# Attention and expert layer, one core: VectorE, GpSimd and ScalarE work moved between slots, and one matmul four steps later

## The chip, the cores and the metric

The kernel runs on one core of a Trainium2 chip. The metric is the time of one execution on the device in microseconds, the median of several runs.

## The reference

The input x has 32 tiles of 128 rows and 1024 columns; a context of the same size gives keys and values. Biases are left out of this sketch.

```
x = x + attention(layernorm(x), ctx) @ Wo      # 32 query heads, 8 key/value heads of 32, softmax over 128 keys
h = layernorm(x)
gate = softmax over the 16 largest of 64 router scores (h @ Wr.T @ keys.T), zero elsewhere
x = x + 2 * ((h @ A.T) * gate, each gate over 8 columns) @ B.T
```

All products are held to float32 accuracy: each operand is split into a high and a low half of 16 bits, and a product is three matmuls (high times high, high times low, low times high). To split keys and values, the kernel scales them by a power of two from their largest magnitude over the whole tile.

## The kernel before

An iteration works on five tiles at once, each in another stage: `n` (normalise x, split it and the context of the next tile), `a` (queries, keys and values), `b` (scores, softmax, first heads times values), `c` (last heads, output projection W0 and W1, first residual, second normalisation) and `d` (router, A, B, second residual). There are 36 iterations, -1 to 34; those from 4 to 29 are a loop on every engine, the others are written out, and in -1 to 2 the weights are split too. Every engine has its own instruction stream in program order, and semaphores join them. An instruction that waits holds up all that follows it on its engine.

TensorE goes through 56 steps in an iteration, eight slots of seven. A step is one eighth of a projection: KV in steps 0 to 7, A 8 to 15, Q0 16 to 23, W0 24 to 31, W1 32 to 39, B 40 to 47, Q1 48 to 55. At the first step of slot g it also computes the scores of head group g (line 608), and at the fifth the product of probabilities and values (lines 624 to 626) of a group two slots behind. `TURN_AT` puts three more things at fixed steps: "S", the router's scores (lines 592 to 594), at step 9; "m" at step 23; "k", the turned keys (line 504), at step 50.

"m" (line 578) is one matmul with a matrix of ones. It spreads over all partitions the largest magnitudes of keys, values and the next tile's context, which VectorE has put on diagonals (`keys_values`, line 883). What reads its result is `key_low` (lines 891 to 901), which makes the scales; the high halves of the keys (`key_high`, ScalarE, line 1210), of the next context (`context_high`) and of the values wait for the scales.

The streams of the other engines are ordered by slots as well. In VectorE's, `head_max(g)` is the score maximum of slot g (line 834), for which ScalarE's exponentials wait; `head_out(g)` (lines 843 and 848) divides a group's output by its sum and frees the one bank of TensorE's values; `out_low` (line 856) makes the low half of the attention output, after ScalarE's high half; SyncE then turns both by transposing DMAs (line 413), and W0 waits for these. `value_low` (line 912) makes the low half of the values, `top_k` (lines 947 to 959, line 952 the subtraction of the largest score) finds the 16 largest router scores, `norm_apply` (line 815) normalises x, with GpSimd's `norm_rstd` (line 1301) ahead of it; `context_max` (line 780) is the largest magnitude of the next context. GpSimd makes the low halves of the probabilities (`probs_low`, line 1328), of x (line 1353) and of the context, adds the bias to the residual (line 1341), and in `tile_scales` makes the factors of the exponentials. SyncE issues all DMAs, in one order.

Of the kernel before, what the change touches and what calls it, by code (L numbers as in the profile page):

```python
# [64 lines left out]

STEPS = 56
SLOT = STEPS // KV_HEADS
TURN_AT = {9: "S", 23: "m", 50: "k"}


def stages(i):
# [29 lines left out]
def xattn_ffn_kernel(nc, x, ctx_t, wq, bq, wkv, bkv, wo, bo, a, b, wr, keys_t, out):  # L101
    with ExitStack() as stack:
# [204 lines left out]
        def turn_at(i, name):  # L307

            b = bank_of(TURNS, name)
            return b, uses(TURNS[b], i, name)  # L310
# [186 lines left out]
        def _(pe):  # L497
# [72 lines left out]
            def turn_step(i, on, name):  # L570
                stage = next(s for users in TURNS for n, s in users if n == name)
                if stage not in on:
                    return
                if name == "m":
                    b, use = turn_at(i, name)
                    pe.wait_ge(turn_free[b], use)
                    pe.wait_ge(kv_spreaded, on["a"] + 1)
                    pe.matmul(turn[b][:, 0:3 * P], ones16[:, :], kv_spread[:, :, :].rearrange("p s t -> p (s t)"), start=True,
                              stop=True).then_inc(turn_ready[b], 1)
                elif name == "k":  # L580
                    pe.wait_ge(k_hi, on["a"] + 1)
                    pe.wait_ge(k_lo, on["a"] + 1)
                    turn_stack(i, name, k_stack, 0)
                elif name == "S":
                    if at(i, 3):
                        pe.wait_ge(w_lo[WR], 1)
                    pe.wait_ge(x1t_turned, 32 * on["d"] + 32)
                    b, use = turn_at(i, name)
                    pe.wait_ge(turn_free[b], use)
                    dst = turn[b][:, 0:EXPERTS]  # L590
                    for k in range(KT):
                        pe.matmul(dst, x1t_h[:, k, :], wr_hl[:, k, 0:EXPERTS], start=(k == 0), stop=False)
                        pe.matmul(dst, x1t_h[:, k, :], wr_hl[:, k, EXPERTS:2 * EXPERTS], start=False, stop=False)
                        m = pe.matmul(dst, x1t_l[:, k, :], wr_hl[:, k, 0:EXPERTS], start=False, stop=(k == KT - 1))
                    m.then_inc(turn_ready[b], 1)
# [46 lines left out]
                                  stop=True)  # L642
                m.then_inc(fold_ready, 1)

            PEAK_AT = {(1, 1): WR, (1, 8): WO, (1, 29): WA, (2, 8): WB}

            def weight_peak(n):

                at_n = PEAKS.index(n)
                if n == WR:  # L650
                    pe.wait_ge(fold_kept, 1)
                if at_n:
                    pe.wait_ge(w_peak, at_n)
                pe.wait_ge(w_spreaded, at_n + 1)
                pe.matmul(turn[1][:, 3 * P:], ones16[:, :], w_spread[:, :], start=True, stop=True).then_inc(w_max_all, 1)

# [26 lines left out]
        def _(dve):  # L683
# [301 lines left out]
            def iteration(i):  # L985
                on = stages(i)
                a, b, c, d, n = (s in on for s in "abcdn")
                if at(i, FIRST):
                    dve.wait_ge(x_loaded, 16)
                    norm_stats(0, 0, x_in)  # L990
                    first_context()
                head_max(on, 0)
                if b:
                    query(i - 1, on["b"], 1)
                if at(i, 1):
                    weight_scale(WR)
                    weight_spread(WO)
                scale_job(i, 0)
                head_out(i, on, 0)
                weight_job(i, 0)  # L1000
                if at(i, 2):
                    weight_spread(WB)
                head_max(on, 1)
                scale_job(i, 1)
                head_out(i, on, 1)
                if b:
                    value_low(on)
                weight_job(i, 1)
                head_max(on, 2)
                if c:  # L1010
                    out_low(i, on)
                if d:
                    top_k(i, on)
                head_out(i, on, 2)
                if n:
                    norm_apply(0, on["n"], x_in, x_in)
                if a:
                    context_max(i, on)
                    keys_values(i, on)
                if at(i, FIRST):  # L1020
                    for j in range(PAIRS[WKV]):
                        pair_max(WKV, j)
                    weight_spread(WKV)
                    key_value_weights()
                if at(i, 0):
                    pair_max(WO, 0)
                    pair_max(WO, 1)
                if at(i, 1):
                    router_weight()
                weight_job(i, 2)  # L1030
                head_max(on, 3)
                if d:
                    gates(i, on)
                    gated(i, on)
                head_out(i, on, 3)
                if d:
                    gated_low(on)
                if a:
                    query(i, on["a"], 0)
                    key_low(i, on)  # L1040
                scale_job(i, 3)
                weight_job(i, 3)
                if at(i, 1):
                    weight_spread(WA)
                head_max(on, 4)
                if a:
                    key_low_part(on)
                head_out(i, on, 4)
                weight_job(i, 4)
                first_residual(i, on, 0)  # L1050
                head_max(on, 5)
                head_out(i, on, 5)
                weight_job(i, 5)
                first_residual(i, on, 1)
                if c:
                    dve.wait_ge(*emptied(i, "W0"))
                    dve.wait_ge(*emptied(i, "W1"))
                    norm_stats(1, on["c"], x1)
                head_max(on, 6)
                second_residual(i, on, 0)  # L1060
                if c:
                    norm_apply(1, on["c"], x1, x1_norm)
                head_out(i, on, 6)
                if at(i, 0):
                    for j in range(2, 8):
                        pair_max(WO, j)
                weight_job(i, 6)
                head_max(on, 7)
                if c:
                    x1_low(on)  # L1070
                second_residual(i, on, 1)
                head_out(i, on, 7)
                if n and not at(i, FIRST) and (not isinstance(i, int) or i + 2 < TILES):
                    dve.wait_ge(x_loaded, 16 * on["n"] + 32)
                    norm_stats(0, on["n"] + 1, x_in)
                weight_job(i, 7)
                if at(i, 0):
                    fold_router()
                if at(i, FIRST):
                    query_weight()  # L1080
                    dve.wait_ge(x_loaded, 32)
                    norm_stats(0, 1, x_in)
# [5 lines left out]
        def _(act):  # L1088
# [128 lines left out]
            def iteration(i):  # L1217
# [3 lines left out]
                def slot(g):  # L1221
                    exponentials(on, g)
                    probs_high(on, g)
# [14 lines left out]
                weight_job(i, 2)  # L1238
                if d:
                    gate_exponentials(on)  # L1240
                slot(3)
                if d:
                    gated_high(i, on)
                if a:
                    query_high(i, on["a"], 0)
                if n:
                    act.wait_ge(ln_done[0], on["n"] + 1)
                    act.wait_ge(xt_turned, 32 * on["n"])
                    act.activation(xn_h, x_in[:, :], ACT.Copy).then_inc(xn_hi, 1)
                weight_job(i, 3)  # L1250
                if a:
                    key_high(i, on)
                slot(4)
                if n:
                    if a:
                        kb, use = lin_at(i, "KV")
# [21 lines left out]
        def _(pool):  # L1278
# [51 lines left out]
            def iteration(i):  # L1330
                on = stages(i)
                a, b, c, d, n = (s in on for s in "abcdn")
                tile_scales(i, on)
                probs_low(on, 0)
                if at(i, 2):
# [3 lines left out]
                if c:  # L1339
                    pool.wait_ge(res_loaded, 16 * on["c"] + 16)  # L1340
                    pool.tensor_tensor(x_res[:, :], x_res[:, :], bo_all[:, :], ALU.add).then_inc(res_biased, 1)  # L1341
                if n:
                    norm_rstd(0, on["n"])
                for g in range(1, 3):
                    probs_low(on, g)
                if at(i, 2):
                    weight_low(WA, 1, 2)
                probs_low(on, 3)
                if at(i, 2):
                    weight_low(WA, 3, 4)  # L1350
                if n:
                    pool.wait_ge(xn_hi, on["n"] + 1)
                    pool.tensor_tensor(xn_l, x_in[:, :], xn_h, ALU.subtract).then_inc(xn_lo, 1)
                if at(i, 2):
                    weight_low(WA, 5, 6)
                probs_low(on, 4)
# [45 lines left out]
```

## Time and profile before

| | |
|---|---|
| median of 3 runs | 1594.39 us (1593.15 to 1594.95) |
| the profiled execution | 1597.94 us, of them 1596.1 us from the first to the last instruction (the span) |
| TensorE matmul | 1408.5 us busy, 88% of the span |
| VectorE | 1045.1 us, 65% |
| ScalarE | 952.8 us, 60% |
| GpSimd | 585.3 us, 37% |
| TensorE's mean granted clock | 0.964 of full speed |

Busy times are sums over the whole span, the iterations that fill and empty the pipeline included. PE is TensorE's matmul, PEld its weight load, DVE VectorE, ACT ScalarE, POOL GpSimd, SP SyncE. Times in the rows are microseconds from the start of the span.

### The profile page before, as it was taken

Reading aid. Unit: us, or ns where it says so; the run is one execution under the profiler, and the core shown is the slowest. Engines: PE = TensorE matmul, PEld = TensorE weight load, DVE = VectorE, ACT = ScalarE, POOL = GpSimd, SP = SyncE. Lnnn points to the kernel's source line nnn. Section 1 sums busy time; section 2 is a strip of 40 time slices with the busy share of each in tenths; the row PEclk is TensorE's granted clock in tenths of the full one; section 3 lists DMA queues with packets and bytes.
Section 4 is the critical chain, followed back from the end, with each engine's and each line's share of the span. In section 5 each row is a group of like instructions: output and inputs, shape, how many; then the busy total and the mean of one; then the engine's idle time right before and its main releaser. Section 6 shows DMA issues by size and latency. Waiting matters only on the chain.

```text
span 1596.1 us, 43711 instructions
## 1 busy us (share of the span) xinstructions
PE 1408.5 (88%) x15423; PEld 928.1 (58%) x15423; DVE 1045.1 (65%) x2234; ACT 952.8 (60%) x1996; POOL 585.3 (37%) x573
## 2 busy tenths in 40 slices
PE   1645899999999999999999999999999999999765
PEld 0534565666666665666665666566666666666432
DVE  7866566666666776666666676666666677665442
ACT  3356865656666666666666666665657666666520
POOL 1123644343444344334344333433344334343310
PEclk9768899999999999999999999999999999999888
DMA  9434597778877777777877777777787777778642
GB/s 348 168 80 91 119 164 170 176 171 191 191 173 175 163 173 174 180 173 179 194 181 176 169 163 178 172 180 171 187 194 176 172 169 166 178 165 167 142 99 60
DMA packets 578715, 268.03 MB, mean 168 GB/s; under 512 B 515020, under 2 KB 556108, under 8 KB 576877
## 3 DMA queue, kind: packets, MB, share of 16 engines
q1 hardware_dynamic: 578668, 267.43, 71.2%
q8 instruction: 27, 0.44, 0.1%
q14 instruction: 20, 0.16, 0.0%
HBM read 91.17 MB, written 33.55 MB: 78 GB/s over the span
## 4 chain that ended last, share of the span: by engine, by line
PE 68%; DVE 18%; issue 5%; ACT 4%; DMA 2%; POOL 1%; SPq 1%; DVEq 1%; ACTq 0%; POOLq 0%
PE lin L513 47%; PE lin L528 11%; PE scores L608 3%; DVE on_l L856 2%; DVE kv_max L780 2%; ACT wkv_raw L1174 2%; DVE amax L687 2%; DVE kv_max L876 1%; PE pv L625 1%; PE pv L626 1%; DVE kv L873 1%; PE pv L624 1%; DVE k_stack L883 1%; PE turn L504 1%; DVE wo_space L719 1%
## 5 line engine op out<-in xcount | busy, mean ns | idle before, releaser
L1328 POOL TENSOR_TENSOR wkv_raw<-wkv_raw 128x512 f16<-128x512 f32 x256 | 296.6, 1159 | 776.8 <-ACT wkv_raw L1160 776.8
L1174 ACT ACTIVATE wkv_raw<-scores,exp_bias,exp_scale 128x128 f32<-128x128 f32 x1024 | 385.7, 457 | 23.9
L528 PE MATMUL lin<-xt_h,wq_space 128*128 128x128 f16 x4096 | 386.3, 222 | 1.6 <-DVE wq_space L719 1.6
L513 PE MATMUL lin<-wo_space,wkv_raw 128*128 128x512 f16 x1536 | 369.1, 384 | 11.8 <-DMA wkv_raw<-on_l 11.8
L528 PE MATMUL lin<-xt_l,wq_space 128*128 128x128 f16 x2048 | 370.7, 222 | 0.0
L528 PEld LDWEIGHTS lin<-xt_h,wq_space 128*128 128x128 f16 x4096 | 320.7, 99 | 10.9 <-issue 2.0
L1169 ACT ACTIVATE exp_bias<-score_max,exp_minus 128x4 f32<-128x4 f32 x256 | 74.8, 292 | 340.2 <-DVE score_max L834 338.8
L834 DVE TENSOR_REDUCE score_max<-scores 128x4 f32<-128x512 f32 x256 | 175.9, 687 | 118.0 <-PE scores L608 117.3
L513 PEld LDWEIGHTS lin<-wo_space,wkv_raw 128*128 128x128 f16 x1536 | 140.2, 98 | 154.3 <-DMA wkv_raw<-on_l 12.4
L528 PEld LDWEIGHTS lin<-xt_l,wq_space 128*128 128x128 f16 x2048 | 203.2, 99 | 0.0
L513 PE MATMUL lin<-a_space 128*128 128x512 f16 x768 | 189.0, 383 | 9.5 <-DMA a_space<-x_l 8.5
L513 PE MATMUL lin<-b_space 128*128 128x512 f16 x768 | 182.3, 381 | 6.6 <-DMA b_space<-z_l 6.6
L843 DVE RECIPROCAL inv_sum<-pv 128x4 f32<-128x4 f32 x256 | 45.8, 179 | 214.1 <-PE pv L626 212.4
L1160 ACT ACTIVATE wkv_raw<-wkv_raw 128x512 f16<-128x512 f32 x256 | 161.3, 630 | 25.8 <-DMA pt<-wkv_raw 2.7
L624 PE MATMUL pv<-v_parts,pt 128*128 128x33 f16 x1024 | 104.6, 178 | 27.0 <-DMA pt<-wkv_raw 12.1
L513 PEld LDWEIGHTS lin<-b_space 128*128 128x128 f16 x768 | 71.6, 98 | 84.8 <-DMA b_space<-z_l 7.1
L624 PEld LDWEIGHTS pv<-v_parts,pt 128*128 128x128 f16 x1024 | 88.3, 97 | 51.7 <-issue 21.9
L513 PEld LDWEIGHTS lin<-a_space 128*128 128x128 f16 x768 | 69.4, 98 | 80.0 <-DMA a_space<-x_l 10.2
L625 PE MATMUL pv<-v_parts,pt 128*128 128x32 f16 x1024 | 103.7, 178 | 0.0
L626 PE MATMUL pv<-v_parts,pt 128*128 128x33 f16 x1024 | 103.6, 178 | 0.0
L608 PE MATMUL scores<-wkv_raw,qt 96*128 96x128 f16 x1024 | 100.8, 221 | 2.2 <-ACT wkv_raw L1151 1.7
L1341 POOL TENSOR_TENSOR wq_space<-wq_space,bo_all 128x1024 f32<-128x1024 f32 x32 | 76.1, 2379 | 69.8 <-DMA wq_space<-x 69.8
(133 smaller groups left out, 2380.2 us busy)
## 6 DMA issues: line engine op xcount, KB each, us to landing
qt<-q_kept SPq DMA_DIRECT2D x192, 128.0 KB, 2.7
x_in<-x SPq DMA_DIRECT2D x32, 512.0 KB, 3.5
ctx_raw<-ctx_t SPq DMA_DIRECT2D x32, 512.0 KB, 3.8
q_kept<-qf SPq DMA_DIRECT2D x64, 256.0 KB, 2.5
wq_space<-x SPq DMA_DIRECT2D x32, 512.0 KB, 3.8
x_kept<-wo_space SPq DMA_DIRECT2D x32, 512.0 KB, 3.5
out<-x_kept SPq DMA_DIRECT2D x32, 512.0 KB, 2.9
wq_space<-wq SPq DMA_DIRECT2D x4, 1024.0 KB, 15.7
```

Source lines behind the costliest of these rows:

```text
L513: m = pe.matmul(lin[b][:, :], lhs[:, k, :], rhs[:, block, :], start=(k == 0 and n == 0), stop=(k == last and n == 2))
L528: m = pe.matmul(dst, w[:, KT * h + n, e * P:(e + 1) * P], t[:, n, :], start=False, stop=(n == KT - 1 and p == 2))
L608: m = pe.matmul(scores[g % 2][:, j * P:(j + 1) * P], qt[:, j, g, :], kt[:, g, :], start=True, stop=True)
L624: pe.matmul(dst[:, 0:DH + 1], pt[:, par, j, :], v_parts[:, head, 0:DH + 1], start=True, stop=False)
L625: pe.matmul(dst[:, 0:DH], pt[:, par, j, :], v_parts[:, head, DH + 1:2 * DH + 1], start=False, stop=False)
L626: m = pe.matmul(dst[:, 0:DH + 1], pt[:, par, GROUP + j, :], v_parts[:, head, 0:DH + 1], start=False, stop=True)
L834: dve.tensor_reduce(score_max[:, par, :], heads, AX_X, ALU.max).then_inc(s_maxed, 1)
L1160: act.activation(p_h[par], probs[:, par, :], ACT.Copy).then_inc(p_hi, 1)
L1169: act.activation(exp_bias[:, g % 2, :], score_max[:, g % 2, :], ACT.Copy, scale=exp_minus[:, 0:1]).then_inc(s_biased, 1)
L1174: e = act.activation(probs[:, g % 2, head], scores[g % 2][:, head], ACT.Exp, bias=exp_bias[:, g % 2, j:j + 1], scale=exp_scale[:, 0:1])
L1328: pool.tensor_tensor(p_l[par], probs[:, par, :], p_h[par], ALU.subtract).then_inc(p_lo, 1)
L1341: pool.tensor_tensor(x_res[:, :], x_res[:, :], bo_all[:, :], ALU.add).then_inc(res_biased, 1)
```

## The change

On TensorE, m goes from step 23 to step 27. On VectorE, `norm_apply` goes from slot 2 to slot 0, ahead of `head_out(0)`; `context_max` and `top_k` go from slot 2 to slot 1, ahead of `head_out(1)`; `key_low` goes from ahead of `head_max(4)` to behind it, and `key_low_part` behind `head_out(4)`. On ScalarE, the high half of x goes from behind the exponentials of slot 3 to ahead of them, and `key_high` behind those of slot 4. On GpSimd, `norm_rstd` goes to the head of the iteration, and the low half of x ahead of `probs_low(3)`. In the first iterations m and the matmuls of the weights' maxima, which write the same bank, get waits for each other's readers, and one of these matmuls goes from step 29 to step 40.

```diff
--- before.py
+++ after.py
@@ -65,7 +65,7 @@
 
 STEPS = 56
 SLOT = STEPS // KV_HEADS
-TURN_AT = {9: "S", 23: "m", 50: "k"}
+TURN_AT = {9: "S", 27: "m", 50: "k"}
 
 
 def stages(i):
@@ -572,6 +572,8 @@
                 if stage not in on:
                     return
                 if name == "m":
+                    if isinstance(i, int) and i < 3:
+                        pe.wait_ge(w_peak, (3, 5, 7)[i])
                     b, use = turn_at(i, name)
                     pe.wait_ge(turn_free[b], use)
                     pe.wait_ge(kv_spreaded, on["a"] + 1)
@@ -642,7 +644,7 @@
                                   stop=True)
                 m.then_inc(fold_ready, 1)
 
-            PEAK_AT = {(1, 1): WR, (1, 8): WO, (1, 29): WA, (2, 8): WB}
+            PEAK_AT = {(1, 1): WR, (1, 8): WO, (1, 40): WA, (2, 8): WB}
 
             def weight_peak(n):
 
@@ -651,6 +653,10 @@
                     pe.wait_ge(fold_kept, 1)
                 if at_n:
                     pe.wait_ge(w_peak, at_n)
+                if n in (WR, WO, WB):
+                    pe.wait_ge(*turned(0 if n in (WR, WO) else 1, "m"))
+                if n == WA:
+                    pe.wait_ge(*turned(1, "m"))
                 pe.wait_ge(w_spreaded, at_n + 1)
                 pe.matmul(turn[1][:, 3 * P:], ones16[:, :], w_spread[:, :], start=True, stop=True).then_inc(w_max_all, 1)
 
@@ -996,12 +1002,18 @@
                     weight_scale(WR)
                     weight_spread(WO)
                 scale_job(i, 0)
+                if n:
+                    norm_apply(0, on["n"], x_in, x_in)
                 head_out(i, on, 0)
                 weight_job(i, 0)
                 if at(i, 2):
                     weight_spread(WB)
                 head_max(on, 1)
                 scale_job(i, 1)
+                if a:
+                    context_max(i, on)
+                if d:
+                    top_k(i, on)
                 head_out(i, on, 1)
                 if b:
                     value_low(on)
@@ -1009,13 +1021,8 @@
                 head_max(on, 2)
                 if c:
                     out_low(i, on)
-                if d:
-                    top_k(i, on)
                 head_out(i, on, 2)
-                if n:
-                    norm_apply(0, on["n"], x_in, x_in)
                 if a:
-                    context_max(i, on)
                     keys_values(i, on)
                 if at(i, FIRST):
                     for j in range(PAIRS[WKV]):
@@ -1037,15 +1044,16 @@
                     gated_low(on)
                 if a:
                     query(i, on["a"], 0)
-                    key_low(i, on)
                 scale_job(i, 3)
                 weight_job(i, 3)
                 if at(i, 1):
                     weight_spread(WA)
                 head_max(on, 4)
                 if a:
+                    key_low(i, on)
+                head_out(i, on, 4)
+                if a:
                     key_low_part(on)
-                head_out(i, on, 4)
                 weight_job(i, 4)
                 first_residual(i, on, 0)
                 head_max(on, 5)
@@ -1238,19 +1246,19 @@
                 weight_job(i, 2)
                 if d:
                     gate_exponentials(on)
+                if n:
+                    act.wait_ge(ln_done[0], on["n"] + 1)
+                    act.wait_ge(xt_turned, 32 * on["n"])
+                    act.activation(xn_h, x_in[:, :], ACT.Copy).then_inc(xn_hi, 1)
                 slot(3)
                 if d:
                     gated_high(i, on)
                 if a:
                     query_high(i, on["a"], 0)
-                if n:
-                    act.wait_ge(ln_done[0], on["n"] + 1)
-                    act.wait_ge(xt_turned, 32 * on["n"])
-                    act.activation(xn_h, x_in[:, :], ACT.Copy).then_inc(xn_hi, 1)
                 weight_job(i, 3)
+                slot(4)
                 if a:
                     key_high(i, on)
-                slot(4)
                 if n:
                     if a:
                         kb, use = lin_at(i, "KV")
@@ -1330,6 +1338,8 @@
             def iteration(i):
                 on = stages(i)
                 a, b, c, d, n = (s in on for s in "abcdn")
+                if n:
+                    norm_rstd(0, on["n"])
                 tile_scales(i, on)
                 probs_low(on, 0)
                 if at(i, 2):
@@ -1339,18 +1349,16 @@
                 if c:
                     pool.wait_ge(res_loaded, 16 * on["c"] + 16)
                     pool.tensor_tensor(x_res[:, :], x_res[:, :], bo_all[:, :], ALU.add).then_inc(res_biased, 1)
-                if n:
-                    norm_rstd(0, on["n"])
                 for g in range(1, 3):
                     probs_low(on, g)
                 if at(i, 2):
                     weight_low(WA, 1, 2)
+                if n:
+                    pool.wait_ge(xn_hi, on["n"] + 1)
+                    pool.tensor_tensor(xn_l, x_in[:, :], xn_h, ALU.subtract).then_inc(xn_lo, 1)
                 probs_low(on, 3)
                 if at(i, 2):
                     weight_low(WA, 3, 4)
-                if n:
-                    pool.wait_ge(xn_hi, on["n"] + 1)
-                    pool.tensor_tensor(xn_l, x_in[:, :], xn_h, ALU.subtract).then_inc(xn_lo, 1)
                 if at(i, 2):
                     weight_low(WA, 5, 6)
                 probs_low(on, 4)
```

## Rows read from the trace of the kernel before

**Rows 1.** Engine table, one steady iteration: us, busy (x instructions), PEclk, DMA share, GB/s.

```profile
731.61:776.15 44.54, 42.77 (x484) 28.34 (x482) 30.08 (x67) 28.25 (x60) 17.68 (x18) 1.00 0.75 177
```

**Rows 2.** TensorE's waits (total, times, longest): whole span, 240:1400, 210:245, 1400:1445 us, in order.

```profile
PE turn L578 <- DVE k_stack L883: 63.3, 31, 7.3
...
PE turn L578 <- DVE k_stack L883: 46.4, 26, 2.0
...
PE turn L578 <- DVE k_stack L883: 2.9, 1, 2.9
...
PE turn L578 <- DVE k_stack L883: 1.4, 1, 1.4
```

**Rows 3.** TensorE timeline of that iteration: start us, us, line, operation [idle before <- releaser].

```profile
738.86 0.19 PE L594 MATMUL turn<-wr_hl,a_space 128*128 128x64 f16 x1
...
745.63 0.18 PE L626 MATMUL pv<-v_parts,pt 128*128 128x33 f16 x1
...
749.23 0.28 PE L528 MATMUL lin<-xt_h,wq_space 128*128 128x128 f16 x2
...
749.34 0.22 PE L528 MATMUL lin<-xt_l,wq_space 128*128 128x128 f16 x1
...
751.33 0.32 PE L578 MATMUL turn<-k_stack,ones 128*128 128x384 bf16 x1 [1.77 <-DVE k_stack L883]
...
752.16 0.81 PE L513 MATMUL lin<-wo_space,wkv_raw 128*128 128x512 f16 x3
```

**Rows 4.** VectorE timeline, from the score maximum of slot 2 to the maxima matrix.

```profile
742.86 0.69 DVE L834 TENSOR_REDUCE score_max<-scores 128x4 f32<-128x512 f32 x1 [1.08 <-PE scores L608]
...
743.47 1.22 DVE L856 TENSOR_TENSOR on_l<-wq_space,on_h 128x1024 f16<-128x1024 f32 x1
...
746.30 0.21 DVE L959 MATCH_REPLACE8 struck<-top_b,struck 128x64 f32<-128x64 f32 x1
...
746.95 1.04 DVE L815 TENSOR_SCALAR x_in<-x_in,mean_var,rstd 128x1024 f32<-128x1024 f32 x1
...
747.91 1.21 DVE L780 TENSOR_REDUCE kv_max<-ctx_raw 128x1 f32<-128x1024 f32 x1
...
749.04 0.73 DVE L873 SCALAR_TENSOR_TENSOR kv<-lin,kv_scale,bkv_all 128x512 f32<-128x512 f32 x1
...
750.63 0.56 DVE L883 TENSOR_TENSOR k_stack<-ident,kv_max 128x384 bf16<-128x384 f16 x1
```

**Rows 5.** VectorE timeline, the same iteration: slots 0 and 1, and around slot 4.

```profile
734.92 0.18 DVE L843 RECIPROCAL inv_sum<-pv 128x4 f32<-128x4 f32 x1 [1.20 <-PE pv L626]
...
740.69 0.18 DVE L843 RECIPROCAL inv_sum<-pv 128x4 f32<-128x4 f32 x1 [2.90 <-PE pv L626]
...
756.74 0.54 DVE L891 TENSOR_REDUCE kv_max_all<-turn 128x3 f32<-128x384 f32 x1
...
759.12 0.68 DVE L834 TENSOR_REDUCE score_max<-scores 128x4 f32<-128x512 f32 x1
```

**Rows 6.** GpSimd and VectorE timelines near the end of the span: one operation of each.

```profile
1495.01 3.08 POOL L1341 TENSOR_TENSOR wq_space<-wq_space,bo_all 128x1024 f32<-128x1024 f32 x1 [3.04 <-DMA wq_space<-x]
...
1496.45 1.69 DVE L952 TENSOR_SCALAR shifted<-score,top_a 128x64 f32<-128x64 f32 x1
```

**Rows 7.** GpSimd timeline of the same iteration.

```profile
739.14 2.35 POOL L1341 TENSOR_TENSOR wq_space<-wq_space,bo_all 128x1024 f32<-128x1024 f32 x1 [2.13 <-DMA wq_space<-x]
...
741.46 0.74 POOL L1301 TENSOR_TENSOR rstd<-var_eps,minus_half 128x1 f32<-128x1 f32 x1
...
756.47 2.13 POOL L1353 TENSOR_TENSOR xn<-x_in,xn 128x1024 f16<-128x1024 f32 x1 [0.79 <-ACT xn L1249]
```

**Rows 8.** ScalarE timeline: first activation of slot 0.

```profile
733.16 0.30 ACT L1169 ACTIVATE exp_bias<-score_max,exp_minus 128x4 f32<-128x4 f32 x1 [0.67 <-DVE score_max L834]
```

**Rows 9.** SyncE timeline, one transpose; and DMA issues (xcount, us from issue to landing).

```profile
746.20 1.32 SPq L413 DMA_TRANSPOSE wkv_raw<-on_l  x1
...
wkv_raw<-on_l SPq DMA_TRANSPOSE x25, 3.3
```

## Prediction

> **What bounds the kernel now.** I read the table of the page first, then the engine table of one iteration of the steady loop, then TensorE's waits, then the timelines around the one wait that is left, and last the queues of the other engines. In the steady loop an iteration lasts 44.54 us; TensorE is busy for 42.8 of them, VectorE for 30, ScalarE for 28, GpSimd for 17.5, and TensorE's clock is granted at 1.00, so the 2.4 GHz level [rows 1]. TensorE is the bound, and the reader should ask what it stands still for. Between 240 and 1400 us its list of waits has one entry: the matmul of the maxima, "m" (line 578), waits for VectorE's line 883, 46.4 us in 26 iterations, 1.8 each, never more than 2.0 [rows 2]. Nothing else in that stretch, neither scores, values, a bank nor a transpose, is late for TensorE.
>
> The loss is a little more than the printed 1.77. The last matmul before m starts at 749.34 and m at 751.33; matmuls of this kind start every 0.055 us (a pair at 749.23, the next at 749.34), so m could have started at 749.40. The loss is 1.93 us (the model's end of a matmul hides the rest) [rows 3]. Why m is late is read on VectorE: it takes up the score maximum of slot 2 at 742.86, as soon as TensorE allows it, and is then busy without a pause that matters: the low half of the attention output, top-k (to 746.51), the output of a head, the normalisation of x (746.95), the maximum of the context (747.91), keys and values (749.04), their maxima, and line 883 from 750.63 to 751.19 [rows 4]. m is at the end of this row of work.
>
> **The change, part by part.**
>
> *Out of the chain.* Top-k goes into slot 1. It takes from the end of line 856, 744.69, to 746.51: 1.82 us. The normalisation (1.04) goes to slot 0, the context's maximum (1.21) to slot 1 [rows 4]. Together 4.1 us leave the stretch ahead of line 883; all of it lands in time in which VectorE waits for TensorE: 1.20 us ahead of the head's output of slot 0 and 2.90 ahead of that of slot 1 [rows 5]. Without that cover they would cost their 4.1 us on the same chain, and nothing would be gained. The 1.04 fits into 1.20. In slot 1, 1.21 and 1.82 make 3.03 against 2.90, and top-k can't begin before the router's scores, whose last matmul starts at 738.86 [rows 3]; so about 739.1. There it meets the GpSimd addition of the bias, 739.14 to 741.49 [rows 7]. Near the end of the span the same pair met: the addition ran from 1495.01 to 1498.09, and line 952 of top-k, begun at 1496.45, ended at 1498.14 after 1.69 us [rows 6]. So I let top-k stand until 741.5: its last steps then end at about 742.8, and head output 1 at 743.3 instead of 741.2. Head output 1 and the low half of the values take 1.1 us together (from 740.69 to the idle 1.08 ahead of 742.86 [rows 4, 5]), so score maximum 2 begins at 743.9, 1.0 late. TensorE doesn't notice: it asks for head output 1 when it begins the values of slot 2, whose last matmul starts at 745.63 [rows 3], over 1.5 us later.
>
> *Line 883 in the new order.* Score maximum 2 to 744.6, line 856 to 745.8, head output 2 (its values are there at 745.9) to 746.4, then from line 873's start to the end of line 883 the 2.15 us of today (749.04 to 751.19): 748.5. GpSimd's xn_l (2.13 us, now at 756.47 [rows 7]) moves to about this time; if line 883 is held by the whole of it, 750.7.
>
> *m at step 27.* Between steps 23 and 27 lie the rest of the Q0 step (751.33 to 752.16 is 0.83 with m; m about 0.17, so 0.66), and three W0 steps of 0.65 (the three matmuls at 752.16 show 0.81, a modelled tail of 0.16 included): 2.6 us, and the values of slot 3, which I leave out. m's inputs are due at 749.40 + 2.6 = 752.0 instead of 749.40 [rows 3]. They are there at 748.5, or 750.7 at worst. The wait goes to zero, with 1.3 to 3.5 us to spare; even at step 23 the reordering would have removed it in the better case.
>
> *Behind m.* key_low waits for m; it moves behind score maximum 4. Today it runs 756.74 to 759.12, 2.4 us, and score maximum 4 stands behind it [rows 5]; that one gets earlier. What follows key_low (the high keys on ScalarE, moved behind slot 4 with it, the context's halves, the key turn at step 50) loses at most those 2.4 us and has the 23 steps from 27 to 50, some 15 us. The high half of x on ScalarE goes ahead of slot 3, where ScalarE waits for VectorE's score maximum; its DMA (x's next load) stays where it was in SyncE's queue. I cost these at nothing.
>
> *GpSimd.* norm_rstd (0.74, [rows 7]) now heads its iteration, and the scales of the exponentials stand behind it. ScalarE at that place waits 0.67 us for VectorE's score maximum anyway [rows 8], so slot 0's exponentials come between 0 and 0.7 late; I take 0.1. Price on TensorE nil, as nothing of ScalarE's is in its list of waits [rows 2].
>
> *What is late next.* With TensorE 1.93 us earlier from step 23 on, W0's first matmul moves from 752.16 to 752.16 − 1.93 − 0.17 = 750.06. It needs the two turned halves of the attention output. The second transpose is issued at 746.20 and such a transpose lands 3.3 us after issue, 749.5 [rows 9]. By the estimate above line 856 ends at 745.8, so the issue need not move. 0.55 us to spare: the thinnest margin of the new order.
>
> *The sum.* 26 iterations at 1.785 + 0.155 (1.93 less 1.77) = 50.5; the iteration at 210 to 245 us 2.9 + 0.16; that of 1400 to 1445, 1.4 + 0.16 [rows 2]: 55.1 us. The other waits of m, 63.3 − 46.4 − 2.9 − 1.4 = 12.6, lie in the first three iterations, where weights are split by VectorE, ScalarE and GpSimd. There m gets new waits for the weights' scales. The bounds are 12.6 gained and, say, 3 lost (one key_low and a bit); I take 2.4, once the 2.4 us of key_low that leave score maximum 4's path in an iteration that VectorE sets. 57.5 in all. The profiled execution took 1597.94 us (span 1596.1), 3.6 above the median of the runs, 1594.39. Its time after: 1540.4; of the median: 1536.9. I predict 1537.
>
> **The rivals.**
>
> *A, the forecast:* TensorE sets the pace at 42.6 us an iteration. For it speaks that m is its only wait. 1531 to 1545, as the first iterations give 12.6 or cost 3, and a late event costs a tenth here and there. Chance 0.73.
>
> *B, W0 waits for the turned attention output.* Head output 1 now stands behind top-k and the held line 952; ScalarE's high half, line 856 and both transposes hang on it. The margin is 0.55 us; if the transposes land half a microsecond later, or line 856 does, W0 waits 0.3 to 1.0 us in each of 28 iterations: 8 to 28 us given back, 1545 to 1565. Against it: line 856 ends well before 746.2 in my estimate. Chance 0.11. A harder form has the hold of [rows 6] fall on line 856: kept by a whole bias addition of 2.35 us [rows 7], it ends at 748.1, the transposes land at 748.3 + 3.3 = 751.6, W0 waits 1.5 us, 28 x 1.5 = 42 us are given back: 1579. Against it: by the time line 856 comes up, at 744.6, the addition is three microseconds past. Chance 0.03.
>
> The Trainium skill (SBUF — State Buffer, Who interferes with whom) states the rule behind this harder form: VectorE's instructions with two SBUF inputs, or in a two-port mode, contend with GpSimd's, and whichever issues first holds the shared ports for its whole instruction. By that rule the trace agrees: line 952 ended 0.05 us after the addition [rows 6].
>
> *C, the change doesn't remove the wait.* If line 883 ended 1.9 us after 752.0, m would cost what it costs now. That is 5.4 us beyond my chain, more than twice the 2.13 of xn_l. About 1592, the first iterations' 2.4 apart from no change. Chance 0.03.
>
> *D, slower.* The same place as B, but past the point where it decides: if the turned output lands more than 1.93 us after W0's new time, at 752.0 instead of 749.5, an iteration is longer than before. Line 856 would have to end at 748.5, 2.7 us after my 745.8; this needs top-k late with the router's scores, which themselves wait on a transpose, and all of VectorE queued behind. Each microsecond past the point is 28 us: 1622. For it: top-k's wait on TensorE now stands ahead of head output 1 and score maximum 2. Chance 0.05.
>
> *E, another small wait* of a half microsecond somewhere in SyncE's queue, 1545 to 1560: 0.05.
>
> **How the numbers follow.** A measurement of this kernel tells about 0.2% (3 us) from no change. Faster: A, B and E, 0.92; same: C, 0.03; slower: D, 0.05. The likeliest is 1537, its own range 1531 to 1545. The 8-in-10 range takes the first iterations' bounds on the fast side (1530) and the lower half of B and most of E on the slow side: 1530 to 1555.
>
> **What would show it.** Line 578 out of TensorE's waits in the steady loop; 42.6 us from one router copy (line 947) to the next; VectorE's line 952 at about 1.7 us instead of 0.25, in slot 1, ending with the bias addition; line 883 ending 2 us or more before m. Wrong would be: a wait of line 513 for the transposes of line 413 (B, D), line 578 still in the list (C), a granted clock below 1.00, or first iterations (to 240 us) that last longer than before.

## The result and the profile after

The changed kernel took 1546.1 us in the median of 4 runs (1544.81 to 1546.35), the kernel before 1594.67 us beside it: a ratio of 0.9693, with a 95% interval of 0.9677 to 0.9710. A second group of runs, with the changed kernel as a control, gave 1544.0 us and 0.9677 (0.9662 to 0.9691). It is 3% faster; 48.6 to 51.6 us went, where 57.5 were forecast. The profiled execution took 1544.81 us (span 1543.0) against 1597.94 (1596.1) before: 53.1 us less.

Line numbers of the changed kernel are a few higher: m is line 580, the matrix of maxima 889 (883 before), top-k's subtraction 958 (952), the score maximum 840 (834).

The engine table of one iteration of the steady loop, with the columns of [rows 1]:

```profile
706.02:748.90 42.88, 42.65 (x483) 28.11 (x480) 31.88 (x67) 28.28 (x60) 17.40 (x18) 1.00 0.78 183
```

The iteration lasts 42.9 us instead of 44.5, and TensorE is busy for 42.65 of them. Its waits in the steady loop (total, times, longest), to be compared with [rows 2]:

```profile
PE pv L626 <- DMA pt<-wkv_raw: 1.9, 9, 0.3
PE lin L513 <- DMA wkv_raw<-on_l: 0.3, 1, 0.3
```

The 46.4 us of m are gone. What is left is small, and most of it is a new entry: the values of one slot wait for their turned probabilities. The first scores of iterations 4 and 30 on TensorE's timeline tell where the time was won, first before, then after:

```profile
239.72 0.39 PE L608 MATMUL scores<-wkv_raw,qt 96*128 96x128 f16 x4
...
1399.71 0.39 PE L608 MATMUL scores<-wkv_raw,qt 96*128 96x128 f16 x4
```

```profile
233.64 0.39 PE L610 MATMUL scores<-wkv_raw,qt 96*128 96x128 f16 x4
...
1348.51 0.39 PE L610 MATMUL scores<-wkv_raw,qt 96*128 96x128 f16 x4
```

By iteration 4 the changed kernel is 6.1 us ahead. The 26 iterations of the loop take 1160.0 us before and 1114.9 after, 44.6 and 42.88 each: 45.1 us are won there. Iteration 30 and the emptying of the pipeline add 1.9.

Now the moved work itself, on VectorE's timeline of the iteration whose first scores start at 705.86 (compare [rows 4, 5]):

```profile
709.17 0.18 DVE L849 RECIPROCAL inv_sum<-pv 128x4 f32<-128x4 f32 x1 [0.49 <-PE pv L628]
...
711.95 1.21 DVE L786 TENSOR_REDUCE kv_max<-ctx_raw 128x1 f32<-128x1024 f32 x1
...
713.98 1.75 DVE L958 TENSOR_SCALAR shifted<-score,top_a 128x64 f32<-128x64 f32 x1
...
717.46 0.68 DVE L840 TENSOR_REDUCE score_max<-scores 128x4 f32<-128x512 f32 x1
...
718.27 1.23 DVE L862 TENSOR_TENSOR on_l<-wq_space,on_h 128x1024 f16<-128x1024 f32 x1
...
721.42 0.69 DVE L882 TENSOR_REDUCE kv_max<-kv 128x2 f32<-128x512 f32 x1
...
722.24 2.37 DVE L889 TENSOR_TENSOR k_stack<-ident,kv_max 128x384 bf16<-128x384 f16 x1
...
724.53 0.68 DVE L840 TENSOR_REDUCE score_max<-scores 128x4 f32<-128x512 f32 x1
...
728.41 1.23 DVE L830 TENSOR_TENSOR z_l<-b_space,z_h 128x512 f16<-128x512 f32 x1 [1.34 <-ACT z_h L1153]
...
730.16 0.67 DVE L840 TENSOR_REDUCE score_max<-scores 128x4 f32<-128x512 f32 x1
```

and on GpSimd's, the bias addition and the low half of x (compare [rows 7]):

```profile
713.32 2.36 POOL L1351 TENSOR_TENSOR wq_space<-wq_space,bo_all 128x1024 f32<-128x1024 f32 x1 [1.98 <-DMA wq_space<-x]
...
722.06 2.14 POOL L1358 TENSOR_TENSOR xn<-x_in,xn 128x1024 f16<-128x1024 f32 x1
```

The reader should see two long operations. Line 958 of top-k takes 1.75 us instead of 0.25, and ends 0.05 us after the bias addition. Line 889 takes 2.37 us instead of 0.56: it starts 0.2 us after GpSimd began the low half of x (722.06 to 724.20) and ends 0.4 us after it. Over the loop the mean of line 889 is 2.1 us in 26 executions. Score maximum 3 stands behind it and starts at 724.53. ScalarE's rows follow from that:

```profile
707.50 0.30 ACT L1177 ACTIVATE exp_bias<-score_max,exp_minus 128x4 f32<-128x4 f32 x1 [0.76 <-POOL exp_minus L1324]
...
725.24 0.30 ACT L1177 ACTIVATE exp_bias<-score_max,exp_minus 128x4 f32<-128x4 f32 x1 [3.26 <-DVE score_max L840]
...
727.76 0.61 ACT L1153 ACTIVATE z_h<-b_space 128x512 f16<-128x512 f32 x1
```

The exponentials of slot 3 wait 3.26 us for that maximum, and behind them stands the high half of the gated product (727.76); VectorE's low half (728.41 to 729.64) needs this. SyncE, which has long issued the second transpose of the attention output (720.88), issues the two of the gated product only now and, behind them, that of the probabilities of slot 3:

```profile
720.88 1.33 SPq L413 DMA_TRANSPOSE wkv_raw<-on_l  x1
...
729.74 1.19 SPq L413 DMA_TRANSPOSE b_space<-z_h  x1
...
730.98 1.27 SPq L413 DMA_TRANSPOSE b_space<-z_l  x1
...
732.57 1.23 SPq L383 DMA_TRANSPOSE pt<-wkv_raw  x1
```

This last one is issued at 732.57, and what needs it starts 3.1 us later. TensorE's rows show the first scores, W0's first matmuls, m, and the values of slot 5 (those of the group whose probabilities were made in slot 3), which wait for that transpose:

```profile
705.86 0.39 PE L610 MATMUL scores<-wkv_raw,qt 96*128 96x128 f16 x4
...
724.32 0.82 PE L513 MATMUL lin<-wo_space,wkv_raw 128*128 128x512 f16 x3
...
726.57 0.33 PE L580 MATMUL turn<-k_stack,ones 128*128 128x384 bf16 x1
...
735.65 0.19 PE L626 MATMUL pv<-v_parts,pt 128*128 128x33 f16 x1 [0.23 <-DMA pt<-wkv_raw]
```

The printed wait of 0.23 us counts from a modelled end, as m's did. In this iteration the values of slot 5 start 29.8 us after the first scores; in the run below in which nothing waits they start at 29.4, so 0.4 us are lost here. Over the loop it is 0.27 in the mean.

### The profile page after: what moved, and what is told of

Its sections match the earlier page's. It is cut to its first block, busy times and chain, and to the rows that moved or that the text cites. A ratio compares the mean times of both kernels' runs of the same rounds, so it can differ in the third digit from the quotient of the medians.

```text
span 1543.0 us, 43712 instructions
## 1 busy us (share of the span) xinstructions
PE 1408.0 (91%) x15423; PEld 926.3 (60%) x15423; DVE 1087.7 (70%) x2234; ACT 952.8 (62%) x1996; POOL 585.4 (38%) x573
## 4 chain that ended last, share of the span: by engine, by line
PE 64%; DVE 11%; ACT 8%; DMA 6%; issue 5%; SPq 4%; POOL 2%; ACTq 0%; DVEq 0%; POOLq 0%
PE lin L513 40%; PE lin L528 14%; SPq L413 3%; ACT wkv_raw L1182 3%; DMA pt<-wkv_raw 3%; PE scores L610 3%; DVE amax L693 2%; PE pv L626 1%; DVE z_l L830 1%; PE pv L628 1%; PE pv L627 1%; DVE score_max L840 1%; DMA wkv_raw<-on_l 1%; DVE kv L879 1%; PE turn L504 1%
## 5 line engine op out<-in xcount | busy, mean ns | idle before, releaser
L513 PE MATMUL lin<-wo_space,wkv_raw 128*128 128x512 f16 x1536 | 373.2, 384 | 17.2 <-DMA wkv_raw<-on_l 17.1
L626 PEld LDWEIGHTS pv<-v_parts,pt 128*128 128x128 f16 x1024 | 87.6, 96 | 70.0 <-issue 29.4
```

Of the source, the lines that this page charges most:

```text
L513: m = pe.matmul(lin[b][:, :], lhs[:, k, :], rhs[:, block, :], start=(k == 0 and n == 0), stop=(k == last and n == 2))
L626: pe.matmul(dst[:, 0:DH + 1], pt[:, par, j, :], v_parts[:, head, 0:DH + 1], start=True, stop=False)
```

## The experiments

Two theories stood after the profile. The first: the loss of 0.27 us in each iteration against the 42.6 of the forecast comes from the moved low half of x, which holds line 889, and runs through score maximum 3, ScalarE, the gated product and SyncE's queue to the values of slot 5. The second: it comes from somewhere else, the held line 958 or SyncE's queue by itself. A third question was what the step of m and the reordering are worth alone.

**m alone.**

```diff
 (kernel before)
-TURN_AT = {9: "S", 23: "m", 50: "k"}
+TURN_AT = {9: "S", 27: "m", 50: "k"}
```

> The kernel before with nothing but m four steps later. Theory (the wait moves on if VectorE's order stays): m itself no longer waits, since line 883 ended at 751.2 and m is due at 752.0 or later; but score maximum 3 still stands behind top-k, the normalisation and the context's maximum, so the exponentials of slot 3, the low half of the gated product and SyncE's transposes behind it stay where they were while TensorE comes 1.9 us earlier; the values of slot 5 then wait about 1.3 us in each iteration for their transposed probabilities. Some 0.6 us an iteration are won: about 1577 us. Rival (the step of m is the whole change): 1546 us, as with the whole change.

Measured: 1574.0 us, ratio 0.9861 (0.9845 to 0.9876). TensorE's waits in the loop (total, times, longest):

```profile
PE pv L624 <- DMA pt<-wkv_raw: 29.0, 27, 1.1
```

m doesn't wait any more, and the values of slot 5 wait a printed 1.1 us in each iteration instead. The copies of the router's scores (line 947, one in each iteration) stand 43.9 us apart, 1.25 more than the 42.6 of a TensorE that waits for nothing; the theory had 1.3. Its total was 3 us off, the rival's 28. The step of m alone is worth 1.4%; by this theory the rest comes from an earlier score maximum 3, which the run with three moves tries.

**The reordering alone.**

```diff
 (changed kernel)
-TURN_AT = {9: "S", 27: "m", 50: "k"}
+TURN_AT = {9: "S", 23: "m", 50: "k"}      # step 27 stays in iterations 0 to 2
```

> The changed kernel with m back at step 23 from iteration 3 on. Theory (the later step is needed because GpSimd's moved subtraction holds line 889): m waits about 0.9 us in each of 27 iterations, since line 889 ends 18.6 us after the iteration's first scores and m at step 23 is due at 17.8; some 0.7 us an iteration longer than the changed kernel: 1564 us. Rival (the reordering alone empties the chain, the step is a spare): no wait, 1546 us.

Measured: 1561.2 us, 0.9782 (0.9766 to 0.9798):

```profile
PE turn L581 <- DVE k_stack L891: 18.9, 24, 1.0
```

m waits up to 1.0 us again. In the changed kernel the held line 889 ends 18.75 us after the first scores, and m at step 23 was expected to be due at 17.8. So neither part is spare in this kernel.

**The low half of x back.**

```diff
 (changed kernel, GpSimd)
-                if n:  [wait for xn_hi; xn_l = x_in - xn_h]
                 probs_low(on, 3)
                 ...
+                if n:  [wait for xn_hi; xn_l = x_in - xn_h]
                 ...
                 probs_low(on, 4)
```

> The changed kernel with the low half of x on GpSimd behind probs_low(3) again, where it was before. Theory (this subtraction, 2.1 us, holds line 889 and with it score maximum 3, and ends up as the wait of the values of slot 5): line 889 takes 0.6 us instead of 2.4, the values of slot 5 don't wait, an iteration takes 42.6 us instead of 42.9: 1539 us. Rival (the 0.27 us an iteration come from SyncE's full queue or from the held line 958): no change, 1546 us.

Measured: 1540.1 us, 0.9648 (0.9635 to 0.9661). VectorE: line 958 still held, line 889 free, and score maximum 3 right behind it; GpSimd's low half of x; SyncE's first transpose of the gated product and that of the probabilities of slot 3:

```profile
712.30 1.39 DVE L958 TENSOR_SCALAR shifted<-score,top_a 128x64 f32<-128x64 f32 x1
...
720.55 0.56 DVE L889 TENSOR_TENSOR k_stack<-ident,kv_max 128x384 bf16<-128x384 f16 x1
...
721.03 0.68 DVE L840 TENSOR_REDUCE score_max<-scores 128x4 f32<-128x512 f32 x1
```

```profile
725.55 2.58 POOL L1361 TENSOR_TENSOR xn<-x_in,xn 128x1024 f16<-128x1024 f32 x1
```

```profile
726.24 1.19 SPq L413 DMA_TRANSPOSE b_space<-z_h  x1
...
729.07 1.23 SPq L383 DMA_TRANSPOSE pt<-wkv_raw  x1
```

Line 889 takes 0.56 us. Its iteration's first scores start at 704.18, so the transpose of the probabilities is issued 24.9 us after them; in the changed kernel it was 26.7. The wait is gone from the loop (one of 0.4 us is left in iteration 30, behind it) and the copies of the router's scores stand 42.6 us apart, the forecast's pace. The low half of x now takes 2.58 us instead of 2.13, in a place where TensorE waits for nothing that hangs on it.

**Top-k back in slot 2.**

```diff
 (changed kernel, VectorE)
-                if d:
-                    top_k(i, on)
                 head_out(i, on, 1)
                 ...
                     out_low(i, on)
+                if d:
+                    top_k(i, on)
                 head_out(i, on, 2)
```

> The changed kernel with top-k back in slot 2. Theory (top-k in slot 1 is held by the bias addition, in slot 2 it isn't, and line 889 is held by the low half of x until the same moment either way): line 958 0.25 us instead of 1.75, line 889 ends as before, no change within 3 us: 1546 us. Rival (top-k's 1.8 us in slot 2 come back as a wait): up to 1.8 us in each iteration, 1546 to 1593 us.

Measured: 1539.5 us, 0.9644 (0.9631 to 0.9658). No theory had this: I expected no change, the rival a loss, and it is faster. VectorE's score maximum 2, lines 958 and 889 and score maximum 3, and SyncE's transpose of the probabilities:

```profile
714.82 0.69 DVE L840 TENSOR_REDUCE score_max<-scores 128x4 f32<-128x512 f32 x1 [0.29 <-PE scores L610]
...
717.20 0.26 DVE L958 TENSOR_SCALAR shifted<-score,top_a 128x64 f32<-128x64 f32 x1
...
720.52 1.45 DVE L889 TENSOR_TENSOR k_stack<-ident,kv_max 128x384 bf16<-128x384 f16 x1
...
721.89 0.68 DVE L840 TENSOR_REDUCE score_max<-scores 128x4 f32<-128x512 f32 x1
```

```profile
729.92 1.23 SPq L383 DMA_TRANSPOSE pt<-wkv_raw  x1
```

Line 958 is 0.26 us again, as the theory said. What it missed is the start of the chain. In the changed kernel the held line 958 delays score maximum 2 (11.6 us after the first scores, here 11.25, the first scores being at 703.57), and with it the exponentials of slot 2, GpSimd's operations behind them and so the low half of x that holds line 889. All of it comes 0.35 us earlier here: line 889 ends 18.4 us after the first scores instead of 18.75, the transpose is issued at 26.35 instead of 26.7. That takes most of the loss, which is 0.4 us in the iteration shown of the changed kernel; the copies stand 42.68 us apart, so 0.07 an iteration is left. Either hold alone makes little or no loss, the two together make it, so the second theory was half right.

**SyncE's order.**

```diff
 (changed kernel, SyncE)
                 turn_probs(on, 2)
+                turn_probs(on, 3)
                 if d:
                     ...
                     turn_parts(z_hi, z_lo, on["d"] + 1, z_parts, (zt_h, zt_l), zt_turned)
-                turn_probs(on, 3)
```

> The changed kernel with SyncE's transpose of the probabilities of slot 3 ahead of the two transposes of the gated product. Theory (the held line 889 reaches TensorE only through SyncE's queue, where that transpose stands behind the two): line 889 still takes 2.4 us, but the values of slot 5 no longer wait, 42.6 us an iteration: 1539.5 us. Rival (the delay reaches TensorE by another way, or the gated product's turn, now 1.3 us later, becomes the wait): 1546 us or more.

Measured: 1539.2 us, 0.9647 (0.9631 to 0.9663). VectorE's line 889 in it:

```profile
674.85 2.19 DVE L889 TENSOR_TENSOR k_stack<-ident,kv_max 128x384 bf16<-128x384 f16 x1
```

It is held as long as before, and the loop still runs at 42.6 us. So the delay reaches TensorE only through the transpose that stands behind two others in SyncE's queue. The control in the same group took 1544.0 us, 4.8 more; the intervals of the two just touch, but no run of either lies among those of the other.

**Three moves of the change.**

```diff
 (kernel before)
+TURN_AT = {9: "S", 27: "m", 50: "k"}
+ norm_apply(0) ahead of head_out(0), norm_rstd(0) at the head of GpSimd's iteration
+ context_max ahead of head_out(1)
```

> The kernel before with three of the change's moves: m at step 27, the normalisation of x to slot 0 (with norm_rstd at the head of GpSimd's iteration) and the context's maximum to slot 1; top-k, key_low, the low half of x and ScalarE's order as before. Theory (score maximum 3 must come some 1.3 us earlier than with m alone, and these two make 2.2): no wait left in the steady loop, 42.6 us an iteration, about 1541 us. Rival (top-k or key_low have to go too): part of the 1.2 us an iteration stays, 1550 to 1574 us.

Measured: 1541.1 us, 0.9660 (0.9646 to 0.9673), no wait of TensorE in the loop, 42.6 us an iteration. Top-k, key_low, the low half of x and ScalarE's order needn't move at all.

**Both back.**

```diff
 (changed kernel: the low half of x and top-k both back, as above)
```

> The changed kernel with both the low half of x and top-k at their old places. Theory (at 42.6 us an iteration TensorE alone sets the pace, and a further microsecond on VectorE is worth nothing): 1539.5 us, as with either alone. Rival (the two gains of 6 us add up): 1533 us.

Measured: 1539.5 us, 0.9653 (0.9639 to 0.9666). The copies stand 42.6 us apart, as with the low half of x alone. The two gains don't add up: at 42.6 us TensorE sets the pace, and taking more off VectorE's chain wins nothing.

**The control.**

> The changed kernel once more, for the comparisons of this group: 1546 us by every theory.

Measured: 1544.0 us, as told above. Its waits in the loop have the same two entries as the first profile's; that of the values is 1.7 us in 7 times.

The variants at 42.6 to 42.7 us took 1539 to 1541 us in the median, ratios of 0.9644 to 0.9660 to the kernel before. That is 3 to 7 us less than the changed kernel's two medians; the intervals of three of them touch or overlap the control's, so what shows the gain is the pace of the loop more than the totals.

## Why the prediction was right, and where it missed

*The bound and the wait.* Right. m's wait was the only one in the loop, its loss 1.93 us an iteration against the printed 1.79 (the copies of the router's scores stand 44.54 us apart before and 42.61 where nothing waits), and it vanished. With all waits gone (the low half of x back, SyncE's order, three moves) the loop runs at the 42.6 us that were worked out.

*Out of the chain, into VectorE's waits.* Right. The normalisation and the context's maximum cost nothing in their new places. Line 958 was forecast to stand until the bias addition's end and did: 1.75 us. Score maximum 2 was forecast 1.0 us late; against its place after the first scores it came 0.35 late (11.6 us instead of 11.25): line 958 ended when forecast, but what stands between it and score maximum 2 took 1.7 us (713.98 + 1.75 to 717.46), where I had given it 2.4.

*Line 883 in the new order.* The worse end, 750.7 on the old clock, 19.1 us after the first scores, was nearer the truth than the better, 16.9: it was 18.75. With the low half of x back it was 16.9, so the hold is the whole difference. The Trainium skill (SBUF — State Buffer, Who interferes with whom) says that a VectorE instruction with two SBUF inputs contends with a GpSimd instruction that reads SBUF, that the shared port pair is an exclusive lock, and that the order of issue decides which of the two blocks. The rows agree: line 889 has two inputs in SBUF, started 0.2 us after GpSimd's subtraction, and ended 0.4 us after it.

*Behind m and "What is late next": the step that failed.* I carried the held line 883 to m, found 1.3 us to spare there, and stopped. The next instruction on VectorE is score maximum 3, and the sum has no term for it: I didn't ask who waits for it, and that is ScalarE's exponentials, the gated product, two transposes and the transpose behind them, for which the values of slot 5 wait. "What is late next" looks at W0's transposes alone and calls their 0.55 us "the thinnest margin of the new order". The trace of the kernel before has a thinner one, here score maximum 3, the transpose of its probabilities and the values of slot 5:

```profile
751.10 0.68 DVE L834 TENSOR_REDUCE score_max<-scores 128x4 f32<-128x512 f32 x1
...
759.14 1.23 SPq L383 DMA_TRANSPOSE pt<-wkv_raw  x1
...
762.93 0.18 PE L624 MATMUL pv<-v_parts,pt 128*128 128x33 f16 x1
```

Such a transpose lands 3.1 us after its issue (the median of that kernel), here at 762.2, 0.7 us ahead of the values; W0's second one was there at 749.5, 2.7 us ahead of its matmul at 752.16 [rows 3, 9]. A TensorE that is 1.93 us earlier has to wait 1.2 us there, unless score maximum 3 comes earlier by as much. It came only 0.8 us earlier (18.7 us after the first scores instead of 19.5), because line 889 ahead of it was held; 0.4 us are missing, the loss of the iteration shown above. So the term of the sum that was too large is 26 x 1.94 = 50.5 us; between the first scores of iterations 4 and 30, 45.1 were measured. Rival E ("another small wait of a half microsecond somewhere in SyncE's queue") names the right queue and the right kind of time with a chance of 0.05; it could have been worked out from these rows.

*GpSimd's norm_rstd.* Right. The scales of the exponentials now end the wait of slot 0 (0.76 us, put down to the exponentials' scale instead of the score maximum of [rows 8]), and the activation starts 1.64 us after the first scores instead of 1.55: 0.1 late, as taken.

*The margin at W0 (rival B).* It held, with less to spare than I thought. The second transpose of the attention output is issued 15.0 us after the first scores instead of 14.6 [rows 9]; I had said that it needn't move. With 3.3 us to landing it is there at about 724.2, and W0's first matmul starts at 724.32. In the loop one wait of 0.3 us is all that shows; in iteration 3 W0 did wait, for 1.9 us (below). Rivals C and D didn't happen: m's inputs were ready at 724.6 and m ran at 726.57, 2.0 us to spare where 1.3 to 3.5 were forecast.

*The first iterations.* The total was right by luck. Taken were 2.4 us up to iteration 3 and 3.1 for iteration 3, together 5.5; measured were 4.5 (its first scores start at 187.00 instead of 191.51) and 1.6, together 6.1. The sum gave `key_low` as the reason for its 2.4; no run shows that. In iteration 3 the wait of m did go, but others took its place. TensorE's waits between the first scores of iterations 3 and 4, before and after:

```profile
PE turn L578 <- DVE k_stack L883: 2.9, 1, 2.9
PE pv L624 <- DMA pt<-wkv_raw: 0.6, 1, 0.6
```

```profile
PE lin L513 <- DMA wkv_raw<-on_l: 1.9, 1, 1.9
PE pv L626 <- DMA pt<-wkv_raw: 1.5, 1, 1.5
```

The printed waits are 3.5 us and 3.4. What went there is busy time of TensorE, 44.7 us before and 43.2 after, at a mean granted clock of 0.95 and 1.00 (1.00 is the 2.4 GHz level).

*The median.* The sum was made against a profiled execution 3.6 us above its median, and carried over unchanged. The profiled executions differ by 53.1 us and the medians by 48.6 (51.6 in the second group): the spread of the runs of each kernel, 1.5 to 5 us, is as large as the rest of the miss. The range of the forecast's own case, 1531 to 1545, has the second group's 1544.0 in it and not the first group's 1546.1; that the whole range, 1530 to 1555, has both is owed to the room left for B and E, not to the step worked out for what follows m.

## What to carry to other kernels

When a wait of the bounding engine is taken away, follow the delayed work on every engine until it ends in something that is early, not only until it passes the wait that was removed; here the next wait was 0.3 us long and stood three engines further on. Look for it by the margins in the old trace: whatever has less to spare than the wait that goes will be late next, unless it comes earlier too. An operation of VectorE that is moved beside a long one of GpSimd may have to be counted with nearly the other's whole duration (0.56 us became 2.37 here), and what stands behind it on its engine with it. A transpose or load that the bound waits for should not stand in a DMA queue behind one that is needed later: putting one transpose ahead of two others was worth about as much here as moving the computation.

## What was not expected of the hardware

The hold works in both directions. GpSimd's subtraction of 2.13 us took 2.58 where it began at 725.55 with VectorE's two-input line 830 not finished before 726.15 (the low half of x back), and its bias addition 3.08 instead of 2.35 near the end of the span before [rows 6], where it began at 1495.01 and VectorE's two-input line 856 ran from 1494.68 to 1495.90. A tiny operation on VectorE shows the same: line 894 of the kernel before (three numbers a partition) had a median of 1.30 us, in the iteration of [rows 7] from 757.32 to 758.62 while GpSimd worked on x until 758.60; in the changed kernel, with that work elsewhere, it takes 0.17.

One such hold stands in the late chain of every run. Line 830, the low half of the gated product, has a mean of 1.20 to 1.23 us in the loop of each of them and took 0.68 to 0.69 near the end of the changed kernel's span, with GpSimd idle. In the iteration shown it began 0.5 us after GpSimd's low half of the probabilities (727.93 to 729.09) and ended 0.55 us after it; SyncE's transposes wait for it. No run took this hold away.
